# A four-layer graph network: node stages in turns of four tiles, row transfers in two parts

**Profiler page.** The page is one execution under the profiler, slowest core; times in us unless marked ns, Lnnn a source line. Parts: engine busy times, 40 slices in busy tenths (PEclk is TensorE's granted clock), DMA queues, the critical chain, the costliest instruction groups (busy, mean ns, idle before and its releaser), DMA issues. The chain is left out here.

```text
span 12262.0 us, 195341 instructions
## 1 busy us (share of the span) xinstructions
PE 8008.6 (65%) x38266; PEld 5963.3 (49%) x38266; DVE 7253.7 (59%) x26768; ACT 4433.5 (36%) x11847; POOL 8281.2 (68%) x8449
## 2 busy tenths in 40 slices
PE   4444444644444446778887788888998865565657
PEld 3333333433333335677777755666666652222224
DVE  4565565556556654788888754555555564444444
ACT  2555555545555553555555543111111110000001
POOL 2777777457777773677777724777777437777774
PEclk6555555555555556899999988777777767767776
DMA  2111111111111113555555533333333322222222
GB/s 73 31 31 31 31 31 32 24 40 31 31 31 31 31 31 110 157 160 162 160 161 160 160 85 98 104 101 105 100 107 104 86 77 52 52 52 52 52 52 72
DMA packets 833962, 948.83 MB, mean 77 GB/s; under 512 B 292308, under 2 KB 632471, under 8 KB 819652
## 3 DMA queue, kind: packets, MB, share of 16 engines
q0 software_dynamic: 292864, 549.20, 18.9%
q1 hardware_dynamic: 533364, 389.10, 10.3%
q10 hardware_dynamic: 6912, 3.42, 0.1%
HBM read 859.67 MB, written 96.62 MB: 78 GB/s over the span
## 5 line engine op out<-in xcount | busy, mean ns | idle before, releaser
L1182 POOL DMA_INDIRECT rows<-table,idx x3328 | 3236.6, 973 | 1412.5 <-issue 1013.3
L1182 POOL DMA_INDIRECT rows<-h_rows,idx x1664 | 1629.9, 980 | 813.5 <-issue 486.8
L1168 POOL DMA_INDIRECT rows<-kv_rows,idx x1664 | 1636.4, 983 | 522.1 <-issue 490.1
L1182 POOL DMA_INDIRECT rows<-zs_rows,idx x1664 | 1621.7, 975 | 524.0 <-issue 499.9
L1373 PE MATMUL window<-hot,rows 128*66 128x128 f32 x6656 | 1657.2, 423 | 420.8 <-DVE acc L1282 269.7
L1260 DVE SCALAR_TENSOR_TENSOR picked<-consts,local,acc 128x128 f32<-128x128 f32 x3328 | 1144.4, 344 | 787.3 <-issue 771.0
L1373 PEld LDWEIGHTS window<-hot,rows 128*66 128x66 f32 x6656 | 1284.8, 224 | 542.3 <-DVE acc L1282 321.0
L1347 ACT ACTIVATE hot<-hot,weight,minus 128x128 f32<-128x128 f32 x3328 | 1369.7, 482 | 329.9 <-DVE rescale L1321 309.0
L2472 PEld LDWEIGHTS window<-hot,rows 128*128 128x128 f32 x3328 | 586.8, 265 | 1453.7 <-DVE acc L2443 768.5
L2472 PE MATMUL window<-hot,rows 128*128 128x128 f32 x3328 | 690.2, 372 | 858.9 <-DMA rows<-h_rows,idx 408.0
L1282 DVE SCALAR_TENSOR_TENSOR acc<-acc,rescale,window 66x128 f32 x3328 | 1131.9, 340 | 36.7 <-issue 14.2
(11 more groups left out here) (246 smaller groups left out, 15742.5 us busy)
## 6 DMA issues: line engine op xcount, KB each, us to landing
q_win<-q_rows SPq DMA_DIRECT2D x1664, 64.0 KB
start<-start_row SPq DMA_DIRECT2D x104, 1024.0 KB
rows<-table,idx POOLq DMA_INDIRECT x3328
rows<-kv_rows,idx POOLq DMA_INDIRECT x1664
rows<-zs_rows,idx POOLq DMA_INDIRECT x1664
rows<-h_rows,idx POOLq DMA_INDIRECT x1664
seg_start<-start_row SPq DMA_DIRECT2D x208, 64.0 KB
x<-in_x SPq DMA_DIRECT2D x50, 250.0 KB
```

The costliest lines, as they stand in the source:

```text
L1168: pool.indirect_dma_start(out=rows[slot][:, k, :], out_offset=None, in_=table[:, :], in_offset=bass.IndirectOffsetOnAxis(ap=idx[slot][:, k ...
L1182: pool.indirect_dma_start(out=rows[slot][:, k, :], out_offset=None, in_=table[:, :], in_offset=bass.IndirectOffsetOnAxis(ap=idx[:, g * G + ...
```

**Timings so far.**

| what | value |
|---|---|
| median of 3 runs | 12263.08 us (12262.69 to 12270.34) |
| profiled execution, its own time | 12263.91 us |
| span of its profile | 12262.0 us |
| mean granted TensorE clock, share of full | 0.696 |
| busy: PE, DVE, ACT, POOL | 8008.6, 7253.7, 4433.5, 8281.2 us |
| first node stage | 0 to 191 us |
| second | 2344 to 2524 us |
| third | 4678 to 4957 us |
| fourth, with the end of the pass before it | 7137 to 7557 us |
| fifth | 9702 to 9992 us |
| last | 12137 to 12262 us |

**Computes.**

```python
h = jnp.maximum(_layernorm(x, axis=-1), 0.0)
x = x + gat(gat(h))                  # _L0: two attention convolutions, 128 -> 64 -> 128
h = jnp.maximum(_layernorm(x, axis=-1), 0.0)
x = x + transformer(h)               # _L1: q, k, v, 8 heads, feed-forward 512
h = jnp.maximum(_layernorm(x, axis=-1), 0.0)
x = x + max_aggregation(h)           # _L2
h = jnp.maximum(_layernorm(x, axis=-1), 0.0)
x = x + mean_aggregation(h)          # _L3
...
# one attention convolution of _L0
h = x @ W
e = jax.nn.leaky_relu((h @ a_src)[src] + (h @ a_dst)[dst], NEG_SLOPE)
ex = jnp.exp(e - jax.ops.segment_max(e, dst, num_segments=n_nodes)[dst])
s = jax.ops.segment_sum(ex, dst, num_segments=n_nodes)
out = jax.ops.segment_sum((ex / (s[dst] + EPS))[:, None] * h[src], dst, num_segments=n_nodes) + b
...
# _L2
msgs = z[edge_dst] @ Wd + z[edge_src] @ Ws + edge_weight[:, None] * ww[None, :] + bm
agg = jnp.where(deg[:, None] > 0, jax.ops.segment_max(msgs, edge_dst, num_segments=n), 0)
out = jax.nn.relu(z @ W1a + agg @ W1b + b1) @ W2 + b2
...
# _L3
out = segment_sum(x[edge_src], edge_dst) / jnp.maximum(counts, 1.0)[:, None]
```

**Change tried.** A helper `move_rows` issues each transfer of 125 rows as two, of 112 and of 13 partitions, in all node stages. In the first stage the smallest group of edge tiles comes first, its structure is computed in three pieces behind the scaling, a unit is taken two turns after its transposition is asked for (one before), and the structure's stores go from ScalarE's queue to SyncE's. The second, fifth and last node stages are written anew in unrolled turns of four tiles; the second finds its scores on VectorE from rows instead of by products of a turned h, the fifth adds `b_2` to x on GpSimd instead of by a product, and the last reads `acc` directly instead of ScalarE's copies. In the third stage the store of h1_T is issued ahead of the other stores of a step.

```diff
+def move_rows(eng, to, from_, semaphore):
+    eng.dma_start(to[0:SHARED], from_[0:SHARED]).then_inc(semaphore, 16)
+    eng.dma_start(to[SHARED:NT], from_[SHARED:NT]).then_inc(semaphore, 16)
...
+    SMALL = TILES % WIDE or WIDE
+    GROUPS = [range(0, SMALL)] + [range(a, a + WIDE) for a in range(SMALL, TILES, WIDE)]
     UNITS = [(group, part) for group in range(len(GROUPS)) for part in range(3)]
-    unit_of_turn = {2 * u + 1: u for u in range(len(UNITS))}
-    group_of_turn = {2 * 3 * n: n for n in range(len(GROUPS))}
-    assert max(unit_of_turn) < TURNS and max(group_of_turn) < TURNS
+    piece_of_turn = {max(6 * n - 2, 1) + piece: (n, piece) for n in range(len(GROUPS)) for piece in range(3)}
+    unit_of_turn = {6 * n + 1 + 2 * part if n else 4 + part: 3 * n + part for n in range(len(GROUPS)) for part in range(3)}
+    group_of_turn = {max(6 * n + 1, 4): n for n in range(len(GROUPS))}
+    assert max(unit_of_turn) + 2 <= TURNS
     with Phase() as ctx:
...
+                def store_structure(n):
+                    a, b = GROUPS[n].start, GROUPS[n].stop
+                    chunks = lambda ap: ap[a * P:b * P].rearrange("(t c) -> c t", c=P)
+                    put = lambda to, ap: sp.dma_start(to, ap, allow_slow_non_contiguous=True).then_inc(edges_stored, 16)
+                    sp.wait_ge(group_ready, n + 1)
+                    put(start_row[a * P * P:b * P * P].rearrange("(t c e) -> c t e", c=P, e=P), start[:, a:b, :])
+                    put(chunks(one_seg), whole_c[:, a:b])
+                    put(chunks(win_base), raw_dst[:, a:b, 1])
...
                     if i + 3 < TURNS:
                         sp.wait_ge(y_ready, i + 1)
                         load_x(i + 3)
+                    if i in group_of_turn:
+                        store_structure(group_of_turn[i])
                     if i >= 2:
                         sp.wait_ge(rows_ready, i - 1)
-                        sp.dma_start(turn_rows(table1, i - 2), rows[i % 2][:]).then_inc(rows_stored[i % 2], 16)
+                        move_rows(sp, turn_rows(table1, i - 2), rows[i % 2], rows_stored[i % 2])
+                    if i - 3 in unit_of_turn:
+                        store_unit(unit_of_turn[i - 3])
                 for i in range(TURNS - 2, TURNS):
                     sp.wait_ge(rows_ready, i + 1)
...
-                def structure(n):
+                def structure(n, piece):
...
+                    if piece == 0:
+                        dve.wait_ge(edges_in[n], loads_of[n])
+                        nc.vector.tensor_copy(src_f, raw_src[:, a:b, :])
+                        link(nc.vector.tensor_copy(whole_dst, raw_dst[:, a:b, :]))
+                    elif piece == 1:
+                        nc.vector.tensor_tensor(loc, cur, first, ALU.subtract)
+                        nc.vector.tensor_tensor(start[:, a:b, :], cur, prev, ALU.is_equal)
+                        link(nc.vector.tensor_tensor(is_last[:, a:b, :], cur, nxt, ALU.not_equal))
+                    else:
+                        nc.vector.tensor_scalar(start[:, a:b, :], start[:, a:b, :], -1.0, BIG, ALU.add, ALU.mult)
+                        link(nc.vector.scalar_tensor_tensor(lastl, loc, 1.0, is_last[:, a:b, :], ALU.add, ALU.mult))
+                        nc.vector.tensor_scalar(lastl, lastl, -1.0, None, ALU.add)
+                        nc.vector.tensor_reduce(whole_c[:, a:b], start[:, a:b, :], axis=AX.X, op=ALU.min).then_inc(group_ready, 1)
...
-                    if i - 1 in unit_of_turn:
-                        unit_out(unit_of_turn[i - 1])
+                    if i in piece_of_turn:
+                        structure(*piece_of_turn[i])
+                    if i - 2 in unit_of_turn:
+                        unit_out(unit_of_turn[i - 2])
...
+                def divide(n):
+                    dve.wait_ge(turned, n + 1)
+                    nc.vector.tensor_scalar(rden[n % 2][:], sums_of(n)[:, :, HID + 1], EPS_SM, None, ALU.add).then_inc(den_ready, 1)
+                    dve.wait_ge(den_ready, n + 1)
+                    nc.vector.reciprocal(rden[n % 2][:], rden[n % 2][:]).then_inc(rden_ready, 1)
+                    dve.wait_ge(rden_ready, n + 1)
+                    wait(dve, stored[n % 3], ROWS_MOVED * (n // 3))
+                    for s in range(WIDE):
+                        last = nc.vector.scalar_tensor_tensor(rows[n % 3][:, s, 0:HID], sums_of(n)[:, s, 0:HID], rden[n % 2][:, s:s + 1], bias[:],
+                                                              ALU.mult, ALU.add)
+                    last.then_inc(divided, 1)
+                def times(n):
+                    dve.wait_ge(h_ready, n + 1)
+                    h = rows[n % 3][:, :, 0:HID]
+                    nc.vector.tensor_tensor(parts[n % 2][:], spread(h, [ROW1, WIDE], [0, 2], [1, HID]),
+                                            spread(to_scores[:], [0, WIDE], [HID, 2], [1, HID]), ALU.mult).then_inc(parts_ready, 1)
+                def score(n):
+                    wait(dve, src_ready, n - 1)
+                    wait(dve, dst_turned, n - 1)
+                    dve.wait_ge(parts_ready, n + 1)
+                    nc.vector.tensor_reduce(scores[n % 2][:], parts[n % 2][:], axis=AX.X, op=ALU.add).then_inc(scores_ready, 1)
+                dve.wait_ge(weights_ready, 1)
+                for k in range(TURNS + 1):
+                    if there(k):
+                        divide(k)
+                    if there(k - 1):
+                        times(k - 1)
+                        score(k - 1)
...
+                def relu(n):
+                    act.wait_ge(divided, n + 1)
+                    h = rows[n % 3][:, :, 0:HID]
+                    nc.scalar.activation(h, h, ACT.Relu).then_inc(h_ready, 1)
+                def put_src(n):
+                    act.wait_ge(scores_ready, n + 1)
+                    nc.scalar.activation(rows[n % 3][:, :, HID], scores[n % 2][:, :, 0], ACT.Copy).then_inc(src_ready, 1)
+                def put_dst(n):
+                    act.wait_ge(dst_turned, n + 1)
+                    nc.scalar.activation(acc[:, 1, cols(n)], dst_ps[n % 2][:, 0:TURN], ACT.Copy).then_inc(dst_copied, 1)
...
+                def turn_sums(n):
+                    wait(pe, divided, n - 1)
+                    for s in range(WIDE):
+                        last = nc.tensor.transpose(sums_of(n)[:, s, :], of_tile(acc[0:ROW1, 0, cols(n)], s), ident[0:ROW1, 0:ROW1])
+                    last.then_inc(turned, 1)
+                def turn_dst(n):
+                    pe.wait_ge(scores_ready, n + 1)
+                    wait(pe, dst_copied, n - 1)
+                    for s in range(WIDE):
+                        last = nc.tensor.matmul(of_tile(dst_ps[n % 2], s), spread(scores[n % 2][:, s:s + 1, 1], [0, P]), ident[0:NT, 0:NT],
+                                                start=True, stop=True)
+                    last.then_inc(dst_turned, 1)
+                turn_sums(0)
...
                 for k in range(-1, TURNS + 1):
+                    if there(k - 1):
+                        sp.wait_ge(h_ready, k)
+                        sp.dma_start(h1_T[:, cols(k - 1)], h_T[(k - 1) % 2][:]).then_inc(h_stored[(k - 1) % 2], 16)
                     if there(k + 1):
                         sp.wait_ge(xn_ready, k + 2)
-                        sp.dma_start(turn_rows(x1, k + 1), xn[(k + 1) % 3][:]).then_inc(x_stored[(k + 1) % 3], 16)
+                        move_rows(sp, turn_rows(x1, k + 1), xn[(k + 1) % 3], x_stored[(k + 1) % 3])
                         if there(k + 4):
                             load_x(k + 4)
                     if there(k - 1):
-                        sp.wait_ge(h_ready, k)
-                        sp.dma_start(h1_T[:, cols(k - 1)], h_T[(k - 1) % 2][:]).then_inc(h_stored[(k - 1) % 2], 16)
                         sp.wait_ge(kv_ready, 2 * k)
-                        sp.dma_start(turn_rows(kv_rows, k - 1), kv[(k - 1) % 2][:]).then_inc(kv_stored[(k - 1) % 2], 16)
+                        move_rows(sp, turn_rows(kv_rows, k - 1), kv[(k - 1) % 2], kv_stored[(k - 1) % 2])
                         sp.wait_ge(q_ready, k)
...
+                for k in range(TURNS + 3):
+                    if there(k - 2):
+                        sp.wait_ge(xn_ready, k - 1)
+                        move_rows(sp, turn_rows(x3, k - 2), xn[(k - 2) % 3], x_stored[(k - 2) % 3])
+                        if there(k + 1):
+                            load_x(k + 1)
+                    if there(k - 3):
+                        sp.wait_ge(h_ready, k - 2)
+                        move_rows(sp, turn_rows(h3_rows, k - 3), h[(k - 3) % 2], h_stored[(k - 3) % 2])
...
+                for n in range(TURNS):
+                    pool.wait_ge(x_in[n % 3], ROWS_MOVED * (n // 3 + 1))
+                    nc.gpsimd.tensor_tensor(x[n % 3][:], x[n % 3][:], spread(b_2[:], [0, WIDE], [1, C_IN]), ALU.add).then_inc(x_shifted, 1)
...
+                def aggregate(n):
+                    dve.wait_ge(dst_ready, n + 1)
```

(238 more changed lines are left out.)

344 lines of the change are left out of this document (106 added, 238 removed).

**Effect.** Change in run time: -3.6%.

| | before | after |
|---|---|---|
| median | 12263.62 us | 11819.88 us (11801.07 to 11828.38, 8 runs) |
| ratio to before | | 0.9636, 95% interval 0.9625 to 0.9646 |
| span of the profiled execution | 12262.0 us | 11793.0 us |
| granted TensorE clock, mean | 0.696 | 0.706 |

A forecast was written before the change was run, and what follows sets the result against it. Edge passes, paced by GpSimd's gathers, were to keep their time; the second, fifth, last, third and first node stages were to save 56 + 80 + 25 + 50 + 25 = 236 us, giving 12,027 us, range 11,945 to 12,105.

The forecast's parts named there:

- first stage: First node stage: taking a unit one turn later and structure behind the scaling free about 2 us for 12 units, 25 saved.
- third stage: Third node stage: h1_T's store first and better spread transfers give 9.6 us a turn instead of 11.6, 50 saved.
- the split: Third node stage: transfers of 125 rows are spread better by splitting, counted within that stage's 50 us.
- second stage: Second node stage: 4.9 us a turn instead of 7.1, about 3 of it VectorE work; 122 us, 56 saved.
- fifth stage: Fifth node stage: no bias product, weights loaded once for four tiles; 8.2 us a turn instead of 11.4, 80 saved.
- The wait for h1_T: Third node stage: ScalarE waits about 4 us a turn for h1_T's store, ahead of the kv products; storing it first helps.
- TensorE's clock: Node stages: no saving was assigned to a clock change; 1.2 GHz was named for the second stage only.
- last stage: Last node stage: ScalarE's copies and the round trip go; 4 us a turn instead of 5, 25 saved.
- bias product: Fifth node stage: this product was taken as a sixth of TensorE's 237 busy us, and part of the 80 saved.
- fourth stage: Fourth node stage: TensorE is busy 375 of 420 us, so nothing is gained.
- edge passes: Between the node stages: paced by GpSimd's gathers, they keep their code and their time.
- The feared way to be slower: All six stages: doubled issues on one queue cost 1 us more than saved in about 150 turns, 12,300 us; slower 0.03.

**Why the prediction was wrong.**

The direction was right, the size was not: 444 us were saved where 236 were forecast. Read from the gathers, the stages saved this much:

| stage | forecast | turns and schedule, rows in one transfer | all of the change |
|---|---|---|---|
| first | 25 | 24.7 | 38.2 |
| second | 56 | 94.8 | 97.3 |
| third | 50 | 0.3 | 109.0 |
| fourth | 0 | 3.5 | 4.7 |
| fifth | 80 | 102.6 | 160.1 |
| last | 25 | 18.1 | 39.1 |
| sum | 236 | 244.0 | 448.4 |

The stages are read from the last gather before to the first gather behind. The main cause has two halves. All of the change but the split, that is the stages written anew in turns of four tiles, the new schedule of the first and the new place of one store in the third, saves 244 us of the stages: with each transfer of rows issued as one the whole kernel took 12,017.6 us against 12,263.6. The split, each transfer of 125 rows issued as 112 and 13, saves the other half, 198 us more, down to 11,819.9, because it spreads the rows over more DMA engines. That the first half comes near the 236 of the forecast is luck: 39 us more than forecast in the second stage and 23 in the fifth hide that the third stage, where 50 were forecast, gained nothing without the split.

**The step that failed most: the split.** The forecast said only that 125 rows would be "spread better", and only for the third stage, within its 50 us; in every other stage it put the split at nothing. It saved 109 us in the third, 57 in the fifth, 21 in the last and 14 in the first. The profile before held the size of it: a DMA share of 0.36 in the third stage is 5.8 of 16 engines at work, in a stage that moves 1.5 MB a turn.

The experiments show why. A transfer of n rows is shared by k engines, k the largest divisor of n up to 16: in the stretches of a turn with the fewest engines at work the share is 0.32 with 125 rows (5.1 of 16 engines), 0.26 with 124 and 1 (4.2), and 0.13 with 63 and 62 (2.1), each time at 26 GB/s an engine. So 125 rows go to 5 engines, 25 each, and by the same count 112 go to 16 engines, 7 each. Splitting 120 + 5 left the time at 11,817.5 us, splitting 124 + 1 made it 12,177.0, and 63 + 62 made it 12,312.3, although each issues as many transfers.

The parts of a split add up on the same engines. In the third stage the busiest engine has 10 KB a row and turn (x in, x1, kv and q out) and 16 KB of h1_T: with 125 rows in one that is 25 rows and 272 kB, at 26 GB/s 10.5 us; the stage moved its 1.54 MB a turn at 147 GB/s, which is 10.4 us. With 124 and 1 it is 13.2 us against 13.1, with 63 and 62 (7 + 31 rows) 15.6 against 15.7; if the engines of the 63 had been others than those of the 62, the last would be 12.8. The fifth stage, with 6 KB a row, and the last, with 4, agree: from one transfer to 63 and 62 the busiest engine gets 13 rows more, and a turn grew by (280.4 - 205.2) / 25 = 3.0 and (167.3 - 116.4) / 25 = 2.0 us, 27 and 26 GB/s. With 112 and 13, 8 rows take 3.8 us of a turn, and a turn of the third stage takes 5.9, paced by TensorE, which has no gap there. Which packet went to which engine the views do not show; shown are the shares, the rates and these times.

The Trainium skill states this rule (DMA: Bandwidth & Descriptors, "Why a DMA increments its semaphore by 16 and not by 1"): the number of engines is the largest k up to 16 that divides the slowest dimension, other than 1, of both sides, and on the queues of SyncE and ScalarE they are the lowest-numbered k. By that rule both parts of a split meet on the same lowest engines, and the shares and times above agree.

**The wait for h1_T was a symptom.** The forecast put the third stage's gain on storing h1_T, the turned columns, first. ScalarE did wait some 3.7 us a turn for that store, but because its landing took 12.4 us among transfers that 5 engines carried. With the split it lands in 3.5 us, and with its store put back behind the others the stage kept its 199.1 us. With the new order and one transfer it took 307.8, as before: the wait only moved to the other stores. In this timeline of the third stage with one transfer, ScalarE waits for the store of q and VectorE for the store of kv:

```profile
4706.47 1.29 DVE L933 TENSOR_TENSOR kv<-kv_ps,b_qkv 125x512 f32<-125x512 f32 x2 [2.90 <-DMA kv_rows<-kv]
...
4708.41 0.60 ACT L957 ACTIVATE q<-q_ps 125x512 f32<-125x512 f32 x1 [5.25 <-DMA q_rows<-q]
```

**TensorE's clock gave more back.** The forecast counted nothing for the clock in the third and the fifth stage, granted 0.71 and 0.64 before. In the middle of both stages after, TensorE has no gap and is granted 2.4 GHz. But in the middle of the last stage after it has no gap either and is granted 1.2 GHz, as these windows of the fifth and the last stage show:

```profile
9455.00:9540.00 85.00, 85.00 (x282) 59.44 (x281) 70.35 (x261) 52.89 (x122) 25.39 (x21) 1.00 0.80 241
11715.00:11785.00 70.00, 70.00 (x271) 64.56 (x270) 31.45 (x136) 0.00 (x0) 0.00 (x0) 0.50 0.53 158
```

So the missing gaps alone do not explain the clock, and what else sets it no run here separated. The rows of the fifth stage after show the same pair of passes near 1.2 GHz, in the first turn, and at 2.4 GHz two turns later:

```profile
9443.99 2.04 PE L2368 MATMUL hidden_ps<-agg,w_agg 128*128 128x500 f32 x2 [0.31 <-DVE agg L2308]
...
9452.26 1.00 PE L2368 MATMUL hidden_ps<-agg,w_agg 128*128 128x500 f32 x2
```

So a turn of the fifth stage takes 4.2 us (9476 to 9489 us holds three) where 8.2 were forecast; twice 4.2, an estimate of the same products at 1.2 GHz, is 8.4. With each transfer of rows issued as one it takes 6.6 us: TensorE then waits for columns of z at the head of a turn and is granted 0.89.

```profile
9639.40 1.12 PE L2360 MATMUL dst_ps<-z_T,w_dst 128*128 128x500 f32 x2 [2.14 <-DMA z_T<-h_T]
...
9646.02 1.11 PE L2360 MATMUL dst_ps<-z_T,w_dst 128*128 128x500 f32 x2 [0.48 <-DMA z_T<-h_T]
```

How much of the fifth stage's 102.6 us without the split is clock, and how much is fewer and wider products, no run here separated. One term of it was misread: the bias product was not a sixth of TensorE's time. Its 39.7 us are a sixth of the 237 of the whole stage, but they were counted from 9760 to 9940 us only, where TensorE was busy 155.0 us, a quarter of it, or a fifth of the 190.3 us that its groups there add up to with their overlaps.

**The second stage was priced too high.** 4.9 us a turn were forecast: about 3 us of VectorE work and the rest for products and turns that were given no price. After, the stage's own window is 83 us, 3.3 us a turn, with VectorE busy for 63.7 us (2.5 a turn) and TensorE for 65.4 (2.6 a turn), and in the middle a turn takes 2.6 to 3.1 us. So TensorE's work lies almost wholly beside VectorE's, and the step that failed is the 1.9 us added to VectorE's 3. Little of this is the clock: with each transfer of rows issued as one it was 0.52 there and the stage took 114.4 us, against 111.9 with the whole change and 0.64.

**Right or near:** the fourth stage, with 4.7 us saved and TensorE busy 373 of 418 us; the edge passes, 10,653 us in sum before and 10,633 after in the profiled executions, a difference no larger than the 27 us between the runs of one kernel; and, without the split, the first stage (24.7 us saved, 25 forecast) and the last (18.1, 25 forecast). With the split these two saved 38.2 and 39.1. VectorE's waits for a unit in the first stage did shrink, from 5.5 to 7.3 us to at most 2.7, but which part of the new schedule gave the 24.7 us was not separated. A turn of the last stage takes 3.1 us where 4 were forecast.

**The feared way to be slower**, twice the issues on one queue at 1 us a turn, did not come. (Its sum was off as well: 1 us in each of 150 turns on top of 12,263 is 12,413, not 12,300.) In the third stage after, an issue takes SyncE mostly 0.3 to 0.9 us and at most 2.0; before the change most issues there took about 1.8 us or more, and single ones up to 5.9. That a full queue made them long was not tested by itself.

**What to carry to other kernels.**

Look at the DMA share of a stage before asking which engine is slow: a share that stays at 0.3 to 0.4 while engines wait for transfers says that a few DMA engines carry all, and the partition count of the transfers is the first suspect. Choose tile heights, or split transfers, so that the large count has 16 or 15 as a divisor, and add up the rows that both parts put on the busiest engine; 63 + 62 cost 492 us against 112 + 13. Short windows between the bursts of other transfers show the number of engines most directly. And where a change removes TensorE's last gaps, give a forecast at either clock: the middle of the third and the fifth stage went to 2.4 GHz, and the last stage, without a gap, stayed at 1.2.

**What the hardware showed unexpectedly.**

- Four rows more in the large part turned a gain over the single transfer (12,018 us) into a loss: 120 + 5 rows took 11,818 us, 124 + 1 rows 12,177 us, the same bytes in the same number of transfers.
- A transfer of 128 partitions suffers from its neighbours: the store of h1_T landed after 12.9 us among transfers of 125 rows and after 3.5 us among those of 112 + 13.
- Busy without a gap, TensorE was granted either clock: 2.4 GHz for 85 us in the middle of the fifth stage after, and 1.2 GHz for 70 us in the middle of the last. The busy share by itself did not tell the clock.
- A DMA engine carried 26 GB/s in the third stage whether 5, 4 or 2 of them were at work, and about 20 with 112 + 13 rows, where 13 were at work on average (255 GB/s).
